# Expert rows added into the result in memory, and the first loads of a stage issued in the stage in front

**Trace summary.** How to read it: one execution, slowest core, us unless ns; L and a number is a source line. 1 busy time by engine, 2 the same in 40 slices (tenths; PEclk the granted TensorE clock), 3 DMA queues, 4 the chain that set the end, 5 groups by cost and what they waited for, 6 DMA issues and landing times. The chain is left out here.

```text
span 3863.0 us, 48720 instructions
## 1 busy us (share of the span) xinstructions
PE 3442.9 (89%) x17344; PEld 1580.4 (41%) x17345; DVE 1159.0 (30%) x2148; ACT 955.7 (25%) x1970; POOL 402.5 (10%) x417
## 2 busy tenths in 40 slices
PE   6893889799999998999999799999999989989990
PEld 2552777544444443222222254443344434333440
DVE  4544566403030303666666230000000000000004
ACT  2321555411110100555555211111111111111110
POOL 1100111111020101000000013430000000000007
PEclk8997889899999997999999889999999999999995
DMA  4328877321010102021211501115745384666527
GB/s 138 119 85 217 177 165 168 125 87 42 29 71 0 49 11 66 26 76 50 75 50 58 198 0 46 41 61 206 264 174 205 123 315 147 247 255 260 193 92 217
DMA packets 235123, 476.17 MB, mean 123 GB/s; under 512 B 63399, under 2 KB 64087, under 8 KB 234940
## 3 DMA queue, kind: packets, MB, share of 16 engines
q1 hardware_dynamic: 221660, 443.66, 35.2%
q0 software_dynamic: 10240, 26.67, 2.2%
q10 hardware_dynamic: 3040, 3.44, 0.3%
HBM read 364.90 MB, written 118.73 MB: 125 GB/s over the span
## 5 line engine op out<-in xcount | busy, mean ns | idle before, releaser
L1217 DVE TENSOR_REDUCE d_raw<-d_psM 128x1 f32<-128x512 f32 x512 | 329.4, 684 | 209.6 <-PE d_psM L1046 209.4
L1163 ACT ACTIVATE d_p<-d_psS 128x512 f32<-128x512 f32 x512 | 277.9, 594 | 240.7 <-PE d_psS L1070 239.7
L1046 PE MATMUL d_psM<-d_k,d_q 32*128 32x512 f32 x1024 | 314.8, 681 | 12.2 <-DMA d_v<-v 12.2
L2332 DVE TENSOR_TENSOR e_zT<-e_zT,e_psU 128x512 f32<-128x512 f32 x92 | 63.3, 688 | 731.6 <-PE e_psU L2170 439.3
L1082 PE MATMUL d_psO<-d_p,d_v 128*32 128x512 f32 x1024 | 271.6, 609 | 7.9 <-ACT d_sums L1155 4.2
L1082 PE MATMUL d_psO<-d_p,d_ones 128*32 128x512 f32 x1024 | 271.6, 609 | 0.0
L1070 PE MATMUL d_psS<-d_q,d_k 32*128 32x512 f32 x1024 | 271.6, 602 | 0.0
L1607 PE MATMUL c_psM<-c_xnT,c_w 128*128 128x512 f32 x512 | 223.2, 598 | 3.7 <-ACT c_xnT L1457 3.7
L1616 PE MATMUL c_psA<-c_w,c_hT 128*128 128x512 f32 x512 | 220.4, 592 | 0.0
L2170 PE MATMUL e_psG<-wg,e_zT 128*128 128x512 f32 x480 | 219.3, 599 | 0.0
L2219 PE MATMUL e_psA<-wd,e_hT 128*128 128x512 f32 x480 | 217.4, 595 | 0.0
(11 more groups left out here) (254 smaller groups left out, 5312.2 us busy)
## 6 DMA issues: line engine op xcount, KB each, us to landing
wg<-L_ffn_wg SPq DMA_DIRECT2D x32, 2048.0 KB, 9.4
wu<-L_ffn_wu SPq DMA_DIRECT2D x32, 2048.0 KB, 11.6
wd<-L_ffn_wd SPq DMA_DIRECT2D x32, 2048.0 KB, 10.9
xbuf<-d_zeros SPq DMA_DIRECT2D x16, 1280.0 KB, 6.8
e_zT<-xbuf SPq DMA_DIRECT2D x33, 512.0 KB, 10.3
out_e<-e_hT SPq DMA_DIRECT2D x32, 512.0 KB, 10.2
b_kA<-k SPq DMA_DIRECT2D x64, 220.5 KB
k<-a_pieces SPq DMA_DIRECT2D x8, 1323.0 KB, 4.8
```

The source lines that it names most:

```text
L1046: pe.matmul(psM[bank(p, n)][:], Q[p // 2][r, c * P:(c + 1) * P], K[p // 2][r, h * BANK:(h + 1) * BANK], start=True, stop=True, tile_positi ...
L1163: act.activation(probs[a][i % 2][:], psS[bank(p, n)][:], ACT.Exp).then_inc(exp_done, 1)
L1217: dve.tensor_reduce(raw[:, g, a, c, h:h + 1], psM[bank(p, n)][:], AX.X, ALU.max).then_inc(max_taken, 1)
```

**Starting point.**

| | before |
|---|---|
| time, median of three runs | 3858.38 us (3853.59 to 3866.16) |
| the profiled execution's own time | 3864.92 us |
| its span | 3863.0 us |
| TensorE busy (PE) | 3442.9 us, 89% |
| VectorE / ScalarE / GpSimd busy | 1159.0 / 955.7 / 402.5 us |
| moved by DMA | 476.17 MB, mean 123 GB/s |
| 2600 to 3700 us (experts): PE busy, DMA share | 1043.72 of 1100 us, 0.60 |
| 3720 to 3863 us (end of the experts, combine): PE busy, DMA share | 40.00 of 143 us, 0.52 |

**Computes.**

```python
B, N, D = ...                       # 2048 tokens of 512
E, G, K = (32, 8, 4)                # experts, groups, experts chosen for a token
H, SH = (1024, 1024)
shared = silu(xf @ sg) * (xf @ su) @ sd
...
top_scores, top_idx = top_k(masked, K)
gates = softmax(top_scores, axis=-1)
capacity = max(1, int(N / E * K * CAP_FACTOR))        # 320
flat_e, flat_g = top_idx.reshape(-1), gates.reshape(-1)
tok = repeat(arange(N), K)
pos = cumsum(onehot, axis=0)[arange(N * K), flat_e] - 1
keep = pos < capacity
buf = zeros((E + 1, capacity, d)).at[e_s, p_s].set(xf[tok])[:E]
h = silu(einsum('ecd,edh->ech', buf, wg)) * einsum('ecd,edh->ech', buf, wu)
out_e = einsum('ech,ehd->ecd', h, wd)
gathered = out_e[flat_e, minimum(pos, capacity - 1)]
contrib = gathered * (flat_g * keep)[:, None]
routed = zeros_like(xf).at[tok].add(contrib)
return (shared + routed).reshape(b, s, d)
```

**Patch.** Two things are changed.

Every expert's rows are multiplied by their gates on VectorE and added into the result in memory by an indirect DMA with an addition, issued by GpSimd beside the experts. For that each row of `xbuf` carries 16 more words: its token, and the token's four gates and four experts. `route` stores `T1` to the result, four tiles at a time, as the shared expert's rows are done. `out_e` and `combine` are gone. Rows that no token uses are sent to spare rows behind the result. The adds of one expert are waited for before those of the next are issued, and VectorE waits at expert e for the adds of expert e - 2.

The first loads of the last four stages are issued inside the stage in front, into tiles that both stages share: the first step's queries, keys and values of both attentions, the projection's weights and first chunk, and the last stage's weights, first image and `T1`.

```diff
+    def _(pool):
+        def expert(e, it, p, c):
+            for b in range(BLOCKS):
+                k, r = (b - 1) % BLOCKS, NONE if b >= c else P if b else BIG
+                pool.wait_ge(y_ready, BLOCKS * e + (b + 1 if b < fills(c) - 1 else BLOCKS) + 1)
+                pool.sem_inc(begun, 1)
+                pool.indirect_dma_start(out, bass.IndirectOffsetOnAxis(token_of[p][0:r, k:k + 1], 0), Y[p][0:r, k, :], None,
+                                        bounds_check=N + CAP - 1, compute_op=ALU.add).then_inc(adding, 16)
+            pool.wait_ge(adding, 16 * BLOCKS * (e + 1))
+            pool.sem_inc(y_added, 1)
...
+        def whose(e, it, p):
+            dve.wait_ge(x_in[p], 32 * it + 32)
+            dve.wait_ge(y_added, e + 1)
+            dve.scalar_tensor_tensor(own[p][:], X[p][:, :, CHOSEN:CHOSEN + TOP], current[:, 0:1], X[p][:, :, GATES:GATES + TOP],
+                                     ALU.is_equal, ALU.mult).then_inc(meta_step, 1)
+            dve.tensor_copy(token_of[p][:], X[p][:, :, TOKEN]).then_inc(meta_step, 1)
+            dve.wait_ge(meta_step, META * e + 2)
+            dve.tensor_scalar(current[:], current[:], 1.0, None, ALU.add).then_inc(meta_step, 1)
+            dve.tensor_reduce(gate_of[p][:], own[p][:], AX.X, ALU.add).then_inc(meta_step, 1)
...
-                dve.tensor_copy(Y[p][:, b - 1, :], psD[:]).then_inc(y_ready, more(b, fills(c), BLOCKS))
+                dve.tensor_scalar(Y[p][:, b - 1, :], psD[:], gate_of[p][:, b - 1:b], None, ALU.mult
+                                  ).then_inc(y_ready, more(b, fills(c), BLOCKS))
...
+        for q in range(QUARTERS - 1):
+            sp.wait_ge(acc_ready, (q + 1) * T)
+            sp.dma_start(out[q * QUARTER:(q + 1) * QUARTER, :].rearrange("(k p) d -> p k d", p=P),
+                         T1[:, q * T:(q + 1) * T, :]).then_inc(out_begun, 16)
...
-def combine(nc, ctx, block, scr, weights, slot, weight, shared, y_stored, out):
```

The early loads, at the places where they are issued:

```diff
 # window_qkv, in front of the stores of the last image's keys
+                            early.load(sp, t, scr, EARLY[g])
 # window_attention, last body
+                        elif p == 0:
+                            for i in range(2):
+                                sp.wait_ge(stored[i], 16 * (STEPS // (2 * IMAGES) + 1))
+                            chunk0.load(sp, t, scr)
 # proj_mlp_qkv, last chunk
+                        for step in range(FirstSteps.SLOTS):
+                            steps0.load(sp, scr, step)
 # whole_attention, last body
+                            routing0.load(sp, t, scr, p)
```

More of the change, by code:

```diff
@@ L38, with cut, window_qkv @@
 LARGER = (64, 192)
+ROW = D + 16
+TOKEN, GATES, CHOSEN = D, D + 1, D + 1 + TOP
 BANK = 512
-def window_qkv(nc, t, scr):
+SHARED_TILE = TILES * D
+def cut(region, at, shape, dt=F32):
+    words = 1
+    for n in shape:
+        words *= n
+    words = words // 2 if dt == BF16 else words
+    piece = region[:, at:at + words]
+    if dt != F32:
+        piece = piece.bitcast(dt)
+    if len(shape) == 2:
+        return piece.rearrange("p (a b) -> p a b", b=shape[1]), at + words
+    return piece, at + words
+def window_qkv(nc, t, scr, region, early):
     MT = D // P
@@ L197, in _ @@
                     sp.sem_inc(stored[p], 16)
-                with sp.Fori(0, IMAGES) as it:
+                for it in range(IMAGES):
                     for u, (kind, g) in enumerate(UNITS):
+                        if it == IMAGES - 1 and kind == "k" and g < len(EARLY):
+                            if g == 0:
+                                sp.wait_ge(z_ready, IMAGES * IT)
+                                sp.wait_ge(pads_in, 16 * pads)
+                                for p in range(2):
+                                    sp.wait_ge(stored[p], 16 * (NU // 2 + 1))
+                                    sp.wait_ge(v_stored[p], 16 * V_STORES * (IT // 2 + 1))
+                            early.load(sp, t, scr, EARLY[g])
                         sp.wait_ge(split_step, it * (3 * NU) + 3 * NU + 3 * u + 3)
@@ L543, in raster, with __init__, stacks, load @@
             out.rearrange("p (r c) -> p r c", c=SIDE)[:, y:y + r, x:x + c]
-def window_attention(nc, t, scr, G):
+class FirstSlot:
+    def __init__(self, nc, ctx, region, G):
+        at, self.q, self.k = 0, {}, {}
+        for x in G.stacks:
+            self.q[x], at = cut(region, at, (2, G.tokens), BF16)
+        for x in G.first:
+            self.k[x], at = cut(region, at, (2, G.key_cols), BF16)
+        self.v, at = cut(region, at, (G.chunks, 2 * HD))
+        assert at <= SHARED_TILE
+        self.loaded, self.pick_in = (ctx.enter_context(nc.semaphore("first_" + n)) for n in ("loaded", "pick_in"))
+        self.G = G
+    def stacks(self, scr):
+        q3, r3, k3 = scr["q0"], scr["r0"], scr["k0"]
+        return {"A": ([(q3, 0), (q3, 0), (q3, 1), (q3, 1)], [1, 2, 1, 2]),
+                "B": ([(q3, 0), (q3, 2), (r3, 0), (r3, 1)], [0, 1]),
+                "C": ([(q3, 1), (q3, 2), (r3, 2)], [0, 2])}
+    def load(self, sp, t, scr, what):
+        if what == "V":
+            keys = scr["v0"][0].rearrange("(c k) d -> k c d", k=self.G.key_rows)[:, :, 0:2 * HD]
+            sp.dma_start(self.v[0:self.G.key_rows], keys).then_inc(self.loaded, 16)
+            what = "C"
+        q_rows, k_rows = self.stacks(scr)[what]
+        for i, (src, piece) in enumerate(q_rows):
+            sp.dma_start(self.q[what][i * HD:(i + 1) * HD, :, :], src[piece, 0:2 * HD, :].rearrange("(a r) n -> r a n", a=2)
+                         ).then_inc(self.loaded, 16)
+        if what == "C":
+            return
+        for i, piece in enumerate(k_rows):
+            sp.dma_start(self.k[what][i * HD:(i + 1) * HD, :, :], scr["k0"][piece, 0:2 * HD, :].rearrange("(a r) n -> r a n", a=2)
+                         ).then_inc(self.loaded, 16)
+        if what == "B":
+            for at in (64, 96):
+                sp.dma_start(self.k["B"][at:at + 32, :, :], t["pick"].unsqueeze(1).to_broadcast([32, 2, self.G.key_cols])
+                             ).then_inc(self.pick_in, 16)
@@ new lines, with __init__, load @@
+class FirstChunk:
+    def __init__(self, nc, ctx, region):
+        self.w, at = cut(region, 0, (DC, D))
+        self.oT, at = cut(region, at, (DC, BANK))
+        self.xin, at = cut(region, at, (BANK // P, D))
+        self.z, at = cut(region, at, (BANK // P, D))
+        self.w_in, self.o_in, self.x_in = (ctx.enter_context(nc.semaphore("chunk_" + n)) for n in ("w_in", "o_in", "x_in"))
+    def load(self, sp, t, scr):
+        sp.dma_start(self.w, t["proj_w"].rearrange("(c p) n -> p c n", p=P)).then_inc(self.w_in, 16)
+        sp.dma_start(self.oT, scr["o0"][0:D, 0:BANK].rearrange("(c p) n -> p c n", p=P)).then_inc(self.o_in, 16)
+        sp.dma_start(self.xin, t["x"][0:BANK, :].rearrange("(k p) d -> p k d", p=P)).then_inc(self.x_in, 16)
@@ new lines, with __init__, load @@
+class FirstSteps:
+    SLOTS = 4
+    def __init__(self, nc, ctx, region):
+        at, self.q, self.k, self.v = 0, [], [], []
+        for _ in range(self.SLOTS // 2):
+            for of in (self.q, self.k):
+                tile, at = cut(region, at, (TOK,))
+                of.append(tile)
+        for _ in range(self.SLOTS):
+            tile, at = cut(region, at, (TOK // P, 2 * HD))
+            self.v.append(tile)
+        self.weighed, self.sums = [], []
+        for of in (self.weighed, self.sums):
+            for _ in range(2):
+                tile, at = cut(region, at, (BANK,))
+                of.append(tile)
+        assert at <= SHARED_TILE
+        self.loaded = [ctx.enter_context(nc.semaphore(f"steps_loaded{s}")) for s in range(self.SLOTS)]
+    def load(self, sp, scr, s):
+        rows, half = slice(s * 2 * HD, (s + 1) * 2 * HD), slice(s % 2 * 2 * HD, (s % 2 + 1) * 2 * HD)
+        sp.dma_start(self.q[s // 2][half, :], scr["q1"][rows, :]).then_inc(self.loaded[s], 16)
+        sp.dma_start(self.k[s // 2][half, :], scr["k1"][rows, :]).then_inc(self.loaded[s], 16)
+        sp.dma_start(self.v[s], scr["v1"][0].rearrange("(c k) d -> k c d", k=P)[:, :, rows]).then_inc(self.loaded[s], 16)
@@ new lines, with __init__, tile, sem @@
+class FirstRouting:
+    def __init__(self, nc, ctx, weights):
+        def tile(name, shape):
+            return ctx.enter_context(nc.sbuf_tensor("early_" + name, shape, F32))
+        def sem(name):
+            return ctx.enter_context(nc.semaphore("early_" + name))
+        self.T1, self.OW = tile("t1", [P, TILES, D]), tile("w_out", [P, DC, D])
+        self.oT0, self.shared = weights[0][0], weights[1]
+        self.w_in, self.o_in, self.shared_in = sem("w_in"), sem("o_in"), sem("shared_in")
+        self.t_in = [sem(f"t_in{q}") for q in range(N // BANK)]
+    def load(self, sp, t, scr, lot):
+        T = BANK // P
+        if lot == 0:
+            sp.dma_start(self.OW[:], t["w_out"].rearrange("(c p) n -> p c n", p=P)).then_inc(self.w_in, 16)
```

(72 more changed lines are left out.)

199 lines of the change are left out of this document (87 added, 112 removed).

**Forecast.** The prediction took TensorE as the bound, busy 3442.9 of 3863.0 us, and cut its idle time: 3858 - 84 (tail) - 36 (stage starts) + 1 (adds beside the experts) = 3739 us, range 3715 to 3775.

**Outcome.** The kernel now needs 2.9% less time.

The changed kernel takes 3748.93 us, the median of four runs (3747.64 to 3750.9), against 3859.59 us before, now the median of four runs too (3853.59 to 3866.16). The ratio is 0.971, with a 95% interval from 0.9693 to 0.9727: 110.7 us less. The profiled execution took 3749.26 us, its span is 3747.5 us.

A forecast was written before the change was run, and what follows sets the result against it.

The forecast's parts named there:

- the tail: After the last expert's row store: 64 gathers and additions, 91 us with TensorE idle, all go; 84 us taken off.
- 9 us for the new tail: After the last matmul's rows: one multiplication, three adding transfers of about 1.3 us issue each, one landing of 3.58 us.
- the stage starts: First matmuls of the four later stages: TensorE waits 35.7, 16.0, 12.2 and 25.0 us; together 36 us taken off.
- 6.5, 10, 8 and 12: Microseconds taken off, in order, at the starts of window attention, projection, whole attention and last stage.
- the step that failed: Window attention start: VectorE's constants end at 332.52, first matmul ran at 339.05, so only 6.5 us can go.
- The other two, 8 and 12 us forecast: Whole attention's start, 8 of 12.2 us of waiting; last stage's start, its load of 12.06 us goes.
- the adds cost 1 us beside the experts: Among the experts: adding transfers replace plain stores, with small VectorE operations and output rows written; 1 us added in all.
- a queue that nobody waits for: Beside the experts: about 8 us of adds per expert, of its 36 us, not waited for until two experts later.
- My guess that an add is worth two plain transfers: Beside the experts: gathers take 1.4 us each, three adds at twice that are about 8 us for an expert.
- the last start's 12: Last stage's start: the load after the stage's own start took 12.06 us and goes; the rest is drain.
- The strongest way to a slower kernel: Among the experts: adds of 14 us rather than 3 outlast an expert's 36 us, VectorE waits; about 3900 us; slower 0.04.

**Why the prediction was right, and where a step was off.**

The forecast was 3739 us (3715 to 3775); 3748.93 was measured. It was right in direction and size, though one step failed and one term hit by two misses that cancel. The forecast took 119 us off, 110.7 came.

**The main cause: the tail.** The old kernel gathered and added every token's four expert rows after the last expert, with TensorE idle; the new one adds them into the result in memory beside the experts. The forecast took 84 us for this. In the two traces the time from the last expert's matmuls to the end fell from 101.7 to 17.5 us, 84.1 us. With this half of the change alone, the early loads put back, the kernel took 3781.58 us against 3863.17, 81.6 us less, and TensorE's work in front of the tail was no shorter. About three quarters of the 110.7 us are this, the other quarter is the early loads (28 us by the ratios 0.9783 and 0.971 to the old kernel's time).

The 84 us of the forecast hit by luck in part. It counted 94 us away: the last store of an expert's rows, 3.15 us, and the 91 us from its end to the last gather's landing. The old tail was 101.7 us, since 2.0 us passed ahead of that store, and 5.6 us after the last gather went to four more multiply-adds and the last store of the result. It left 9 us for the new tail. The last add did land 8.9 us after the last matmuls, but then GpSimd's closing DRAIN took 7.91 us, and the new tail was 17.5 us. The two misses, 7.6 and 8.5 us, cancel.

**Mis-sized: the stage starts.** The forecast took 36 us off at four starts: 6.5, 10, 8 and 12. Measured from the end of one stage to the first work of the next they gave -2.8, 5.9, 6.8 and 11.6 us, 21.5 together.
- The window attention is the step that failed. I had reasoned that its first matmul can move up from its load, at 339.05, to the end of VectorE's constants, at 332.52. That takes for granted that the stage's own start stays where it is. It did not: it moved from 316.86 to 324.29, with the constants behind it, and the first matmul came 1.6 us later. The early loads were issued among the last stores of keys of the stage in front, and two of these stores then took 11.8 and 14.7 us to land. ScalarE waited 6.24 and 6.35 us for their buffers, and so the last keys were computed and stored late. With the window attention's loads put back to their own stage the same stores landed in 6.4 and 4.9 us, and the stage started at 315.64. One early load also took 13.39 us to issue, but the last store was issued 0.02 us after its data were ready, so this did not hold up the stage's end. Issued behind those stores the loads did no better: the stores landed in time, but the stage could not end before the loads were issued, 18.4 us, and started at 328.97. What they saved came at a wait that I had not priced, 9.15 us at the first scores, and with these loads put back to their own stage the whole took 3750.5 us, the same. That the constants bind the first matmul was right: with half of them on GpSimd it came 9.1 us after the stage's start in place of 16.4, but the next wait took half of that back and the time was 3744.8 us, within its interval of the changed kernel's.
- In the projection stage the wait for the load went from 16.0 to 4.6 us, but the next group of matmuls then waited 4.8 us for work that GpSimd does on the first chunk with a loaded constant. Hence 5.9 us and not 10.
- The other two, 8 and 12 us forecast, gave 6.8 and 11.6.

**Right in its sum, wrong in its reason: the adds cost 1 us beside the experts.** I had argued that they run in a queue that nobody waits for. Set against the old kernel the net is small: TensorE waited 13.2 us for rows there, and 11.7 to 17.1 us in the five traces with adds. But they are not free. Without them the kernel took 3725.56 us, 25 us less by the ratios: 9 us of it in the tail, 13 us from the last stage's first matmul to the last expert's, where the waits for rows fell from 17.1 to 2.9 us, the loads of rows landed in 9.3 us in place of 10.9 and the loads of weights in 7.6 to 9.9 us in place of 9.8 to 12.9. That the old kernel's plain stores of the same rows carried a like cost, and that the exchange therefore comes out even, fits its 13.2 us of waits; no run took these stores out. The page "DMA: Bandwidth & Descriptors" of the Trainium skill (section "Issuing engines are not separate DMA queues") says that transfers issued by SyncE, ScalarE and GpSimd end on the same 16 DMA engines and interleave there; these landing times agree.

My guess that an add is worth two plain transfers held for the DMA engines' time: written over in place of added, the same 12.2 MB took 1.0% of it against 2.2%, and the kernel 3739.19 us. It did not hold for GpSimd's issue, which the guess was made for: an add occupied GpSimd for 1.43 us, where I had taken twice 1.4. The page "Collectives: The Full Stack" of the Trainium skill (section "The bandwidth ceiling: the fold count and why AG ≠ RS ≠ AR") says that a ReduceScatter is slower than an AllGather, which only copies, not for its adding but because the addition needs two source reads. The 7968 packets against 5024 go that way, and no run here separates the read from the addition.

**Not settled.** From the last stage's first matmul to the last expert's the changed kernel is 7.7 us shorter than the old one, though its waits for rows are 3.9 us longer. What shrank is TensorE's own busy time: among the experts it was 1091.9 us in place of 1103.2 for nearly the same stretch of matmuls (x3789 and x3795), at a mean granted clock of 0.99 in place of 0.98. Why the clock was higher is open. Inside the window attention executions of one code drift too: at the first transposes of the next stage the changed kernel, the one without adds and the one with plain writes, which are the same up to there, led the old one by 7.1, 11.1 and 9.6 us. From 540 to 640 us, in that window attention, their mean granted clock was 0.84, 0.88 and 0.86, and 0.84 in the old kernel. Differences of this size between single traces are not to be read as effects of the change.

**What carried the forecast.** The tail's 84 us is seven tenths of the forecast and came out at 84.1 in the traces, by two misses that cancel; the last start's 12 came out at 11.6 for the reason given, a load that left the stage's start. The strongest way to a slower kernel, adds of 14 us each that stall VectorE, did not come up: they landed in a median of 5.4 us.

**What to carry to other kernels.**

A closing pass that only gathers and sums what a long stage produced is worth nearly its whole length once the sum is made beside that stage; price what stays by the last unit's own chain, and then by what the program does after its last transfer. Before moving a load to the stage in front, look at the stores that end that stage: loads issued among them can make them land late, and work that waits for their buffers is late with them. Behind them the loads' own issue time lengthens the stage. A long issue in a queue is not yet a cause; check when the data of the transfer behind it were ready. At a stage start read the second and third wait too, since shortening the first often only uncovers them.

**What the runs showed of the hardware.**

- Issue is not always cheap. SyncE's DMA issues usually take 0.4 to 0.5 us each. One of the early loads, behind 17 other loads and two stores issued in 11 us and with no wait of the program in front of it, took 13.39 us. The same load took 6.73 us when all stood at the window attention's own start, and the old kernel has an issue of 8.31 us there too (at 328.07 us).
- The stores of keys, 1323 KB each, landed in 4.8 to 6.4 us without early loads among them, in four kernels, and in 11.7 to 11.9 and 14.1 to 14.9 us for the first two of the last four with them, in four.
- The closing DRAIN of GpSimd took 7.91 us in all six kernels whose last transfers were its own, adds or writes, and 5.29 us with the transfers left out.
- An indirect transfer that adds occupies GpSimd for 1432 ns in the median, one that writes the same rows for 933 ns, and makes 1.6 times the packets (7968 against 5024) and 2.2 times the DMA engines' time for the same bytes.
- With adds of 2.2% of DMA time beside them the 2 MB loads of weights landed 2 to 3 us later (9.8, 12.9 and 12.6 us against 7.6, 9.9 and 9.7), and TensorE's waits for rows were 11.7 to 17.1 us in five traces against 2.9 us in the one without.
